# Self-attention: the probabilities transposed in 64-row halves, two halves side by side into two banks

### What does this kernel compute?

```python
def attention(x, ctx, Wq, Wk, Wv, Wo, bo):           # self-attention: ctx is x
    q = (x @ Wq).reshape(b, n, HEADS, D_HEAD)         # n = 256, HEADS = 16, D_HEAD = 64
    k = (ctx @ Wk).reshape(b, m, HEADS, D_HEAD)
    v = (ctx @ Wv).reshape(b, m, HEADS, D_HEAD)
    sim = jnp.einsum('bihd,bjhd->bhij', q, k) * SCALE
    attn = jax.nn.softmax(sim, axis=-1)
    out = jnp.einsum('bhij,bjhd->bihd', attn, v).reshape(b, n, HEADS * D_HEAD)
    return out @ Wo + bo
```

### What does the change do?

The transposes of full 128-row tiles become transposes of 64-row halves. Half h holds the rows h*64 to h*64+63 of each tile of p, and goes into bank 4 + h. Each bank holds eight blocks of 64 columns (head, key tile, query tile), and the two halves of a block are issued one right after the other. Banks now belong to a half and no longer to a head, so the rounding and the low part write to `pT_hi` and `pT_lo` in blocks of 64 columns with a stride of 128, and all waits for free banks stand ahead of the first transpose.

```diff
+        def pT_half(h):
+            return bank[4 + h][:, :].rearrange("p (a q) -> p a q", q=DH)
+        def pT_part(buf, G, h):
+            return buf[:, G % 2, :, :].rearrange("p e (a h q) -> p (e a) h q", h=2, q=DH)[:, :, h, :]
...
             def round_pT(G):
                 if cols_of(G) == S:
-                    for e in range(2):
-                        act.wait_ge(y["pT"], 2 * G + e + 1)
-                        nc.scalar.copy(pTh[:, G % 2, e, :], bank[4 + e][:, :]).then_inc(y["pT_hi"], 1)
+                    for h in range(2):
+                        act.wait_ge(y["pT"], 2 * G + h + 1)
+                        nc.scalar.copy(pT_part(pTh, G, h), pT_half(h)).then_inc(y["pT_hi"], 1)
...
             def pT_low(G):
                 if cols_of(G) == S:
-                    for e in range(2):
-                        dve.wait_ge(y["pT_hi"], 2 * G + e + 1)
-                        nc.vector.tensor_tensor(pTl[:, G % 2, e, :], bank[4 + e][:, :],
-                                                pTh[:, G % 2, e, :].bitcast(F32),
+                    for h in range(2):
+                        dve.wait_ge(y["pT_hi"], 2 * G + h + 1)
+                        nc.vector.tensor_tensor(pT_part(pTl, G, h), pT_half(h), pT_part(pTh, G, h).bitcast(F32),
                                                 ALU.subtract).then_inc(y["pT_lo"], 1)
...
             def transpose_p(G):
                 if cols_of(G) == S:
+                    if G == 0:
+                        pe.wait_ge(y["v_lo"], value_product(0, 0))
+                        pe.wait_ge(y["qk_lo"], products_until(0, 2))
+                    else:
+                        pe.wait_ge(y["pT_lo"], 2 * G)
                     for e in range(2):
                         pe.wait_ge(y["exp"], 2 * G + e + 1)
-                        if G == 0 and e == 0:
-                            pe.wait_ge(y["v_lo"], value_product(0, 0))
-                        if G == 0 and e == 1:
-                            pe.wait_ge(y["qk_lo"], products_until(0, 2))
-                        if G >= 1:
-                            pe.wait_ge(y["pT_lo"], 2 * G + e - 1)
-                        for t in range(NT):
-                            for j in range(NT):
-                                last = nc.tensor.transpose(bank[4 + e][:, j * S + t * 128:j * S + (t + 1) * 128],
-                                                           p[:, G % 2, e, t * S + j * 128:t * S + (j + 1) * 128],
-                                                           ident[:, :])
+                        for j in range(NT):
+                            for t in range(NT):
+                                at = (e * 2 * NT + j * NT + t) * DH
+                                both = [nc.tensor.transpose(bank[4 + h][:, at:at + DH],
+                                                            p[h * DH:(h + 1) * DH, G % 2, e,
+                                                              t * S + j * 128:t * S + (j + 1) * 128],
+                                                            ident[h * DH:(h + 1) * DH, h * DH:(h + 1) * DH])
+                                        for h in range(2)]
+                    for last in both:
                         last.then_inc(y["pT"], 1)
```

### What did one profiled run look like?

One profiled execution on the slowest core, in us unless ns is written; L12 is line 12 of the kernel. 1 busy time (PEld: TensorE's weight loads), 2 busy tenths in 40 slices (PEclk: granted clock), 3 DMA queues, 4 the chain that ended last, 5 costly groups with the idle time before them and its releaser, 6 DMA issues.

```text
span 949.5 us, 21112 instructions
## 1 busy us (share of the span) xinstructions
PE 903.6 (95%) x7200; PEld 840.1 (88%) x7200; DVE 756.3 (80%) x1650; ACT 671.6 (71%) x2009; POOL 393.1 (41%) x506
## 2 busy tenths in 40 slices
PE   7999998999999999999998989999999987999998
PEld 6788787898989999999988889999999977899998
DVE  5887779889888888888898888888888886576664
ACT  6677658778787877777787778878878877333433
POOL 1215535334444344444434555656556665110010
PEclk9999999999999999999999999999999997899999
DMA  7231002132111111111123123223312213110100
GB/s 235 78 115 40 9 32 63 31 88 73 22 48 35 36 36 34 36 35 34 40 63 92 39 46 84 63 52 84 78 37 61 58 40 84 34 31 26 35 24 23
DMA packets 85745, 51.67 MB, mean 54 GB/s; under 512 B 43272, under 2 KB 79112, under 8 KB 85640
## 3 DMA queue, kind: packets, MB, share of 16 engines
q1 hardware_dynamic: 85640, 50.32, 20.5%
HBM read 41.64 MB, written 8.65 MB: 53 GB/s over the span
## 4 chain that ended last, share of the span: by engine, by line
PE 73%; ACT 12%; DVE 9%; issue 4%; POOL 1%; DMA 1%; SPq 0%; DVEq 0%; ACTq 0%; POOLq 0%
PE bank L1480 10%; PE bank L1481 9%; PE bank L1482 9%; PE bank L1745 6%; PE bank L1725 5%; PE bank L1497 4%; PE bank L1774 4%; ACT p L834 4%; PE bank L1775 4%; PE bank L1793 3%; PE bank L1795 3%; PE bank L1794 3%; PE bank L1601 2%; PE bank L1603 2%; PE bank L1602 2%
## 5 line engine op out<-in xcount | busy, mean ns | idle before, releaser
L834 ACT ACTIVATE p<-bank,negmax 128x256 f32<-128x256 f32 (+1 forms) x512 | 207.6, 427 | 13.4 <-DVE negmax L1241 10.3
L622 POOL TENSOR_TENSOR oT_scaled<-oT,rsumT 128x256 f32<-128x256 f32 x128 | 95.4, 745 | 284.2 <-DVE oT L1278 168.9
L1480 PE MATMUL bank<-hT_hi,w_hi 128*128 128x256 f32 x640 | 189.3, 296 | 6.9 <-DVE qkT_lo L1310 2.7
L1481 PE MATMUL bank<-hT_lo,w_hi 128*128 128x256 f32 x640 | 179.8, 281 | 0.0
L1482 PE MATMUL bank<-hT_hi,w_lo 128*128 128x256 f32 x640 | 179.7, 281 | 0.0
L1480 PEld LDWEIGHTS bank<-hT_hi,w_hi 128*128 128x128 f32 x640 | 122.3, 191 | 11.4 <-issue 9.2
L1481 PEld LDWEIGHTS bank<-hT_lo,w_hi 128*128 128x128 f32 x640 | 122.2, 191 | 0.0
L1482 PEld LDWEIGHTS bank<-hT_hi,w_lo 128*128 128x128 f32 x640 | 122.0, 191 | 0.0
L844 ACT CAST pT_hi<-bank 128x512 fp32r<-128x512 f32 x128 | 68.9, 591 | 68.5 <-PE bank L1745 68.4
L834 ACT ACTIVATION_READ_ACCUMULATOR p<-bank,negmax 128x1 f32 x512 | 110.3, 215 | 0.0
L1774 PE MATMUL bank<-pT_hi,v_hi_lo 128*128 128x256 f32 (+1 forms) x384 | 100.6, 290 | 10.0 <-DVE oT L1278 7.9
(11 more groups left out here) (204 smaller groups left out, 2724.2 us busy)
## 6 DMA issues: line engine op xcount, KB each, us to landing
rsumT<-rsums_dram SPq DMA_DIRECT2D x256, 64.0 KB, 2.9
w_stage<-in_weights SPq DMA_DIRECT2D x47, 256.0 KB, 4.5
x_in<-x_dram SPq DMA_DIRECT2D x24, 256.0 KB, 3.7
x_dram<-x_out SPq DMA_DIRECT2D x16, 256.0 KB, 3.5
l_x<-in_x SPq DMA_DIRECT2D x4, 512.0 KB, 4.8
x_dram<-l_out SPq DMA_DIRECT2D x4, 512.0 KB, 2.8
rsums_dram<-rsum SPq DMA_DIRECT2D x128, 2.0 KB, 3.3
out_dram<-x_out SPq DMA_DIRECT2D x8, 256.0 KB, 2.1
```

The source lines that it names most:

```text
L622: nc.gpsimd.tensor_tensor(on[:, :].rearrange("p (t q) -> p t q", t=NT), of[:, G % DEEP, :].rearrange("p (t q) -> p t q", t=NT), rT[:, G % ...
L834: last = nc.scalar.activation(p[:, G % 2, e, t * cols:(t + 1) * cols], scores_at(G, e, t), ACT.Exp, bias=negmax[:, G % 2, t, e:e + 1], acc ...
L1480: nc.tensor.matmul(dst, lh, rh, start=(i == 0), stop=False)
L1481: nc.tensor.matmul(dst, lh, rl, start=False, stop=False)
```

### What were the times without the change?

| | |
|---|---|
| time, median of 3 runs | 959.83 us (956.25 to 966.84) |
| the profiled execution's own time | 951.24 us |
| its span in the profile | 949.5 us |
| TensorE matmul busy | 903.6 us, 95% |
| TensorE weight load busy | 840.1 us, 88% |
| VectorE busy | 756.3 us, 80% |
| ScalarE busy | 671.6 us, 71% |
| GpSimd busy | 393.1 us, 41% |
| mean granted TensorE clock | 0.986 |

### Faster or slower?

The kernel needs nearly the same time, 0.47% less.

| | before | changed |
|---|---|---|
| time, median of 13 runs each | 960.37 us (956.25 to 966.84) | 955.98 us (952.24 to 962.56) |
| ratio, 95% interval | | 0.9953 (0.9931 to 0.9975) |
| in a later session, on one chip: 12 and 5 runs | 952.5 us | 945.6 us, ratio 0.992 (0.9893 to 0.9948) |
| the profiled execution's own time | 951.24 us | 955.47 us |
| its span | 949.5 us | 953.4 us |

The kernel is faster by 0.5% in one session and by 0.8% in the other, 4.4 and 6.9 us. The first pair of traces shows the opposite (949.5 and 953.4 us), because each is one execution: the trace of the kernel before is of one that took 951.24 us, less than any of its 13 runs of the first session, and the trace of the changed kernel (955.47 us) is at the median of its own. The experiments come back to that.

A forecast was written before the change was run, and what follows sets the result against it. The prediction took TensorE to bound the self-attention: 0.30 us saved a step, 19 us over 64 steps, 16 us net after VectorE and later waits, giving 944 us, with 928 to 962 in 8 of 10 cases.

The forecast's parts named there:

- TensorE sets the pace, so each nanosecond its transposes lose should shorten a step.: Self-attention: TensorE, busy 349.86 of 360 us, bounds each 5.68 us step, so time saved in transposes shortens the step equally.
- ScalarE's rounding begins at about the same moment.: Self-attention step: rounding waits for all sixteen shorter transposes, no longer the first four, yet starts at about the same moment.
- The rate of two transposes side by side: Self-attention transposes: eight slots of two, each about 0.075 us, between 0.056 and 0.113; saves 0.30 us a step.
- The change from 64-row to 128-row work is moved, not removed.: Self-attention step: the mode change, some 0.12 us, moves from ahead of the transposes to behind them, so it saves nothing.
- Later waits give a few back.: VectorE, then busier than 90%, and later waits reduce the 19 us saving over 64 steps to 16 us net.
- The wait for free banks: Ahead of the self-attention transposes: the stricter wait for the low part has slack, ending at 406.32 against transposes at 408.11.

### Why was the prediction wrong?

The prediction was 944 us, 16 us saved, and the kernel took 955.98 us, 4.4 us less than before. In a later session it saved 6.9 us (952.5 to 945.6). Of the self-attention's 64 steps, eight make one batch of rows, and the six batches in the middle are alike, so the account goes by them. The main cause: the transposes did become faster, by 0.33 us a step, but in two of eight steps TensorE then stood waiting for VectorE, and a batch fell from 46.4 to 44.8 us instead of to 43.6.

- **"TensorE sets the pace, so each nanosecond its transposes lose should shorten a step."** This is the step that failed. It holds in six of eight steps, which became 0.31 to 0.37 us shorter. In the fourth and the sixth step of each batch TensorE ran ahead of ScalarE and VectorE and now waits for them, 0.68 and 0.45 us: for the h tile (the next batch's normalised input) and for the low part of the values, each behind two row maxima of VectorE (1.29 us). These two steps grew by 0.27 and 0.23 us. The mean over the stage, VectorE busy for 308 of 360 us, hid that its work is uneven.
- **TensorE's own busy time hid a wait as well.** In the middle batches of the kernel before it was busy for 277.6 of 278 us, yet with the row maxima cut to half their columns the fourth step of that kernel fell from 6.00 to 5.69 us. So 0.31 us of that step had been a wait for VectorE before anything was changed.
- **That the cause is that chain** is shown from two sides. With the row maxima cut to half their columns, in the changed kernel, only those two steps shrank (to 5.74 and 5.75 us) and the kernel took 934.38 us instead of 945.6. With all waits and signals of the change but whole transposes, only those two steps grew (to 6.34 and 6.08) and the kernel took 959.3 us instead of 952.85.
- **"ScalarE's rounding begins at about the same moment."** True, and that is why it is costly: it had to begin sooner. From the first score matmul of a step to the rounding it took 1.60 us before and takes 1.49 us now, so ScalarE and VectorE gained 0.11 us a step while TensorE gained 0.33. The prediction put this signal behind all sixteen transposes at nothing. With whole transposes and that late signal, the kernel before took 6.4 us more.
- **The rate of two transposes side by side** was put at about 0.075 us and is 0.062: starts within one step are 0, 1, 55, 56, 118, 118, 180, 180 ns and so on in the first trace. The saving on the chain, 0.30 us a step by the prediction, is 0.33. It comes from the two halves running at once: issued one half after the other, the sixteen took 0.80 us on the chain instead of 0.50, and the kernel 950.83 us against 952.85 before. The Trainium skill, "TensorEngine Tiling (Array Packing)", section "Key Properties", says that tiles can load weights and multiply in parallel; the starts agree.
- **"The change from 64-row to 128-row work is moved, not removed."** Right, and put at some 0.12 us. The first matmul behind the transposes takes 0.31 us on the chain, where it took 0.12, so 0.19 us more. The same section of the Trainium skill says that a change of tiling mode drains the engine; no run here takes the drain apart from the rest of the 0.19 us.
- **"Later waits give a few back."** Sized at 3 us of 19. The middle batches give back 1.2 us each, 7 us for six. The first batch gained nothing to speak of (51.8 us before, 52.6 and 51.6 in two traces), and the last, 46.8 us over seven distances, took 47.9 and 44.9. These ends were VectorE's in part before the change: lighter maxima alone took 3.1 and 1.5 us off them in the kernel before.
- **The wait for free banks** had slack, as the prediction said: VectorE ends the low part 2.3 us ahead of the next transposes.
- **The granted clock** has no term in the prediction. In the last batch it was 0.96 before, and 0.93 and 1.00 in the two traces of the changed kernel, which took 47.9 and 44.9 us there. Over the whole program its median was 0.987 before and 0.982 changed in the later session; of five runs of the changed kernel there, the one at 0.978 took 947.6 us and the two at 0.985 took 942.2 and 942.4. A clock lower by 0.005 is worth some 5 us of 945 by estimate (0.005 x 945) if TensorE is the limit throughout. It may be what the time lacks against the stage; no run singles it out.

So the transposes would have given 0.35 us in each of 64 steps, 22 us in all, had every step followed, and the self-attention became shorter by 7.6 us in one trace and 10.9 in the other. The first trace of the changed kernel also shows 9 us lost in the later, untouched stage, beside late loads and the sums behind them. In six later traces, of this kernel and of variants, that stage took 267.8 to 269.0 us (before the change 267.5): this loss is no part of the change. Between the 7.6 to 10.9 us in the stage and the 4.4 to 6.9 us in the time some us remain whose cause stays open, the clock being one candidate.

### What carries over to other kernels?

Where an engine is busy 95% of the time, take the stage apart by step before you book a saving for every step: list for each what the second and third engine have to do in it and how much slack stands before the next wait. A saving on the first engine is worth its size only in steps with such slack. Look at the distance from one matmul to the next there, and not only at idle time: a wait of 0.31 us was hidden in steps that the profile showed as busy. When engines form a ring (transpose, round, exponential, maxima, next product), ask when a faster operation signals, and not only when it ends: here the transposes ended their work sooner by 0.33 us a step and their reader began only 0.11 us sooner. A version of the changed kernel with an earlier signal and the full rate was not tried.

### What did the runs show of the hardware?

- Sixteen transposes of 64x128 float32 tiles, two at a time on the halves of the rows, start every 0.062 us per pair; eight of 128x128 start every 0.109 us (starts 164, 273, 382, 491 ns). One half after the other, sixteen take 0.80 us on the chain: three pairs at the changeover start within 10 ns of each other, and thirteen slots of 0.062 us are left. A slot costs the same whether it holds one transpose or two.
- The first 128-row matmul behind 64-row transposes takes 0.31 us on the chain, behind 128-row ones 0.12.
- ScalarE and VectorE write 64-column blocks with a stride of 128 at the speed of a whole row: 591 and 681 ns both ways.
- The row maximum of 128x512 takes 686 ns, of 128x256 419 ns, so halving the columns leaves 61% of the time.
